# Channel product of a Fourier layer: two units at once in 32-row tiles

## The diff under test

Two neighbouring units go through one call of `channels`. In layers 2 and 3 each unit's product is split into 32x32 tiles: image group `g` goes to columns `g ^ (i + 2k)`, so that the pair fills all sixteen tiles. In layer 1 the raw coordinates are laid out so that a product has 32 rows and 64 columns, eight tiles a pair. In layer 4 a pair is eight products in 64x64 tiles. The permuted images are followed through the buffers: layers 2 and 3 write rows of a pair alternately (`unit_rows`, `z_rows`), `finish` picks another side of `Z`, layer 3's transform over W is cut into four products of 32 weight columns in place of two of 64, with a second table, and its transform over H uses a table with rows reordered. The two tables are two more loads at the start; the raw coordinates come in 8 transfers in place of 16.

```diff
             def channels(n):
-                for i in range(2):
-                    for a in range(2):
+                for k in range(2):
+                    n = 2 * m + k
+                    for i in range(2):
+                        o = bank8(OUT_PAIRS[n % 3] + i)
                         if l == 0:
-                            rows, cols = slice(64 * i, 64 * i + 64), slice(64 * a, 64 * a + 64)
-                            m = mm(bank8(OUT_PAIRS[n % 3] + i)[cols], cw_raw[rows, 128 * (n % 2) + 64 * a:...],
-                                   xr[rows, 512 * (n // 2):512 * (n // 2) + 512]..., start=True, stop=False)
+                            rows = slice(64 * i + 32 * k, 64 * i + 32 * k + 32)
+                            for a in range(2):
+                                cols = slice(64 * a, 64 * a + 64)
+                                ins = mm(o[cols], cw_raw[rows, cols], xr[rows, 512 * m:512 * m + 512]...)
                             continue
-                        rows, cols = (slice(64 * b, 64 * b + 64) for b in (a, a ^ i))
-                        m = mm(bank8(OUT_PAIRS[n % 3] + i)[cols], cw[rows, rows], xcols(n, i)[rows],
-                               start=True, stop=False)
-                m.then_inc(c_ps, 1)
+                        src = unit_rows(l, n)[:, :, HW * i:HW * i + HW]
+                        if l in SIXTEENTHS:                       # layers 2 and 3
+                            for g in range(J):
+                                rows, cols = (slice(32 * b, 32 * b + 32) for b in (g, g ^ (i + 2 * k)))
+                                ins = mm(o[cols], cw[rows, rows], src[rows], start=True, stop=False)
+                            continue
+                        for a in range(2):
+                            rows, cols = (slice(64 * b, 64 * b + 64) for b in (a, a ^ i))
+                            ins = mm(o[cols], cw[rows, rows], src[rows], start=True, stop=False)
+                ins.then_inc(c_ps, 1)
...
             channels(0)
             back_over_h(2)
-            channels(1)
             back_over_h(3)
             for n in range(16):
                 if n < 12:
                     back_over_h(n + 4)
-                if 2 <= n < 15:
+                if n and n % 2 == 0:
                     pe.wait_ge(x_ready, l * 32 + 2 * n - 2)
-                    channels(n + 1)
+                    channels(n // 2)
                 finish(n)
-                if n == 0:
-                    channels(2)
...
+                                if l == 2:                        # transform over W of layer 3
+                                    for b, w in enumerate((over_w, over_w_crossed)):
+                                        p = 64 * e + 32 * b
+                                        m = mm(o[p:p + 32, :, odd], T[u % 2][:, c0 + 2 * b + e:c0 + 128:4],
+                                               w[:, 80 * odd:80 * odd + 80], start=True, stop=True)
```

More of the change, by code:

```diff
@@ L40 @@
 W_MODES = list(range(0, MODES, 2)) + list(range(1, MODES, 2))
+H_ORDER = list(range(0, HW, 2)) + list(range(1, HW, 2))
+SIDE_SWAP, SIXTEENTHS = (0, 3), (1, 2)
 def dft_tables():
@@ L73, in dft_tables @@
             picked[:3, 8 * tt + 2 * q + k2, tt, k2, q] = 1.0
[L74 to L77, removed]
+    copies = np.zeros((128, 2, 2, 32))
+    for odd, i, j, d in np.ndindex(2, 2, J, 3):
+        copies[3 * (j ^ 2 * i) + d, i, odd, 3 * j + d] = 1.0
+    return {"t_over_w": over_w.reshape(128, J * KR), "t_over_w_crossed": over_w[..., ::-1, :].reshape(128, J * KR),
+            "t_over_h": over_h.reshape(128, 4 * KR), "t_over_h_split": over_h[:, H_ORDER].reshape(128, 4 * KR),
             "t_back_h": back_h.reshape(128, 128),
@@ L80, in dft_tables @@
             "t_first_h": over_h.reshape(128, 4 * KR)[:, 0:2 * KR], "t_first_w": first_w.reshape(128, 128),
-            "t_picked": picked.reshape(128, 24), "t_copies": copies.reshape(128, 256),
+            "t_picked": picked.reshape(128, 24), "t_copies": copies.reshape(128, 128),
             "t_quads": np.repeat(np.eye(4), CH, axis=0)}
@@ L109, in build @@
         over_both = arena[:, 0:512]
+        over_w_crossed, over_h_split = take(J * KR), take(4 * KR)
         cwb = take(129)
@@ L156, in build @@
         zero = take(1)
-        cw_raw, cb_raw = take(256), take(2)
+        cw_raw, cb_raw = take(128), take(2)
         used = [0]
@@ L166, in build @@
         xh, Xh, Xraw, first_h, first_w = early(1536), early(960), early(640), early(2 * KR), early(128)
-        picked, copies, lift_rows, lift_t, idle = early(24), early(256), early(128), early(256), early(512)
+        picked, copies, lift_rows, lift_t, idle = early(24), early(128), early(128), early(128), early(512)
         lift_all, lift_w = early(CH), early(768)
@@ L171, in build @@
         xr = x[:, 12288:16384]
-        NCONST = 4
+        NCONST = 6
         consts, biases_loaded, quads_loaded, layer_w = (sem(n) for n in ("consts", "biases_loaded", "quads_loaded", "layer_w"))
@@ L260, in bank8, with unit_rows, z_rows @@
             return ps[:, i, :].rearrange("p (h w) -> p h w", h=8)
-        def xcols(c, i):
-            o, k = divmod(c, 8)
-            return x[:, o * OCT:(o + 1) * OCT].rearrange("p (h i w) -> p i h w", h=HW, i=2)[:, i, 8 * k:8 * k + 8, :]
+        def unit_rows(l, n):
+            pair = x[:, 2048 * (n // 2):2048 * (n // 2) + 2048]
+            if l in SIXTEENTHS:
+                return pair.rearrange("p (r k f) -> p k r f", k=2, f=128)[:, n % 2]
+            return pair.rearrange("p (k r f) -> p k r f", k=2, f=128)[:, n % 2]
+        def z_rows(l, n):
+            first = 16 * (n % 4 // 2)
+            return [first + (2 * h + n % 2 if l in SIXTEENTHS else 8 * (n % 2) + h) for h in range(8)]
         POOL_SPREADS = {n: i + 1 for i, n in enumerate((0, 1, 2, 3, 4, 5, 6, 7, 10, 11, 12, 13, 14, 8, 9))}
@@ L337, in load_raw @@
                 for o in range(OCTS):
[L338 to L342, removed]
+                    first = 12 * (q // 2)
+                    src = t["x"][o, first:first + 12, :].rearrange("r (m k f) -> r k m f", k=2, f=512)[:, q % 2]
+                    dst = xr[32 * q:32 * q + 12, 2048 * o:2048 * o + 2048]
+                    eng.dma_start(dst.rearrange("p (m f) -> p m f", f=512), src).then_inc(xr_loaded, 16)
         def lift_step(n):
@@ L372, in load_v @@
             o, jl, i, jh = qd // 2, qd % 2, m // 2, m % 2
-            p0 = 8 * jh + (4 * o + 2 * i + jl if l else 4 * i + 2 * o + jl)
+            p0 = 8 * jh + (4 * o + 2 * i if l else 4 * i + 2 * o) + (jl ^ i if l in SIXTEENTHS else jl)
             src = S[p0:p0 + 113:16, :].rearrange("p (a f) -> p a f", a=5)
@@ L823, in _ @@
             load_raw(sp)
-            for dst, name in ((back_h, "t_back_h"), (back_w, "t_back_w"), (over_w, "t_over_w"), (over_h, "t_over_h")):
+            for dst, name in ((back_h, "t_back_h"), (back_w, "t_back_w"), (over_w, "t_over_w"), (over_h, "t_over_h"),
+                              (over_w_crossed, "t_over_w_crossed"), (over_h_split, "t_over_h_split")):
                 sp.dma_start(dst, t[name]).then_inc(consts, 16)
@@ L904, in raw_channels @@
                 pe.wait_ge(rows_loaded, 32)
-                mm(bank(RAW_BANK)[:, 0:256], lift_rows[0:12], copies[0:12], start=True, stop=True).then_inc(turned_ps, 1)
+                mm(bank(RAW_BANK)[:, 0:128], lift_rows[0:12], copies[0:12], start=True, stop=True).then_inc(turned_ps, 1)
                 pe.wait_ge(turned_sb, 1)
@@ L908, in raw_channels @@
                 pe.wait_ge(biases_loaded, 16)
-                for odd in range(2):
-                    q = slice(128 * odd, 128 * odd + 128)
-                    mm(bank(RAW_BANK)[:, q], lift_t[:, q], cw, start=True, stop=True)
+                mm(bank(RAW_BANK)[:, 0:128], lift_t, cw, start=True, stop=True)
                 mm(bank(RAW_BANK)[:, 256:258], cw, biases[:, 0:2], start=True, stop=True).then_inc(raw_ps, 1)
@@ L949, in _ @@
                             for odd in range(2):
[L950 to L953, removed]
+                                c0 = odd * 2048 + (2 * k + c) * 128
+                                for e in range(2):
+                                    if l == 2:
[3 more added lines that the diff above has]
+                                                   w[:, 80 * odd:80 * odd + 80], start=True, stop=True)
+                                    else:
+                                        p = 64 * e
+                                        m = mm(o[p:p + 64, :, odd], T[u % 2][:, c0 + e:c0 + 128:2], over_w[:, 80 * odd:80 * odd + 80],
+                                               start=True, stop=True)
                         m.then_inc(y_ps, 1)
@@ L970, in _ @@
                                 m = mm(bank(F2_RING[n % 4])[p:p + 64, 2 * KR * c:2 * KR * c + 2 * KR], Y[:, c0:c0 + 64],
-                                       over_h[:, 2 * KR * ri:2 * KR * ri + 2 * KR], start=ri == 0, stop=ri == 1)
```

(47 more changed lines are left out.)

## The computation

```python
x = coords @ fc0_w + fc0_b                      # 128 images of 64x64, 3 -> 32 channels
x = jnp.transpose(x, (0, 3, 1, 2))
for sw, cw, cb in (...):                        # four layers
    x1 = _spectral_conv(x, sw)                  # rfft2, 20x20 modes mixed over channels, irfft2
    x2 = jnp.einsum('bchw,oc->bohw', x, cw) + cb[None, :, None, None]
    x = _gelu(x1 + x2)
x = jnp.transpose(x, (0, 2, 3, 1))
x = _gelu(x @ fc1_w + fc1_b)
h = (x @ fc2_w + fc2_b)[..., 0]
...                                             # attention and expert layers on h, as a tail
```

## Where the time went without the edit

| what | value |
|---|---|
| time, median of 3 runs | 479.34 us (479.0 to 480.99) |
| span of the profiled execution, slowest core | 475.9 us |
| spans of the eight cores | 469.4 to 475.9 us |
| TensorE matmul busy | 422.7 us (89%) |
| VectorE / ScalarE / GpSimd busy | 268.8 / 198.2 / 210.9 us |
| chain that ended last, by engine | TensorE 64%, VectorE 16%, DMA 6%, issue 5%, ScalarE 5% |
| channel product, layers 2 to 4 (L1033) | 51.9 us busy, 384 matmul records |
| channel product, layer 1 (L1028) | 18.1 us busy, 128 matmul records |

### One profiled run, no edit

How to read it: one execution, slowest core, us unless ns; L and a number is a source line. 1 busy time by engine, 2 the same in 40 slices (tenths; PEclk the granted TensorE clock), 3 DMA queues, 4 the chain that set the end, 5 groups by cost and what they waited for, 6 DMA issues and landing times.

```text
span 475.9 us, 20084 instructions; the slowest of 8 cores (469.4 to 475.9 us)
## 1 busy us (share of the span) xinstructions
PE 422.7 (89%) x9361; PEld 297.2 (62%) x9361; DVE 268.8 (56%) x446; ACT 198.2 (42%) x289; POOL 210.9 (44%) x119
## 2 busy tenths in 40 slices
PE   5698899989989987999899999988988887969992
PEld 2564588989746677995567889736861112436571
DVE  3363669766565869274669756564510005874567
ACT  0260345770114465510244770113458885514531
POOL 1757079965634995746179965200000004330021
PEclk9689999999999999999999999999999999879988
DMA  8522300010350000104300010161000000000000
GB/s 178 119 72 86 112 5 5 11 30 3 86 168 5 4 10 3 32 6 128 124 4 4 10 30 4 30 215 65 4 4 1 1 3 0 0 0 1 1 0 23
DMA packets 10547, 18.88 MB, mean 40 GB/s; under 512 B 4536, under 2 KB 6112, under 8 KB 10336
## 3 DMA queue, kind: packets, MB, share of 16 engines
q1 hardware_dynamic: 7984, 16.22, 11.6%
q10 hardware_dynamic: 2384, 1.36, 1.3%
q0 software_dynamic: 96, 0.02, 0.2%
HBM read 10.78 MB, written 0.26 MB: 23 GB/s over the span
## 4 chain that ended last, share of the span: by engine, by line
PE 64%; DVE 16%; DMA 6%; issue 5%; ACT 5%; SPq 2%; ACTq 1%; DVEq 0%
PE ps L1048 13%; PE ps L970 8%; PE ps L1033 8%; PE ps L1018 6%; PE ps L952 6%; PE ps L1002 5%; ACT arena L1170 4%; PE ps L1098 4%; DVE arena L1260 4%; DMA modes<-modes 3%; PE ps L1028 2%; DVE arena L1188 2%; DVE arena L307 2%; SPq L376 2%; DMA arena<-fc_w 2%
## 5 line engine op out<-in xcount | busy, mean ns | idle before, releaser
L1163 ACT ACTIVATE arena<-ps,arena 128x1024 f32<-128x1024 f32 x64 | 71.3, 1115 | 124.5 <-PE ps L1048 124.5
L1260 DVE STREAM_TRANSPOSE arena<-ps 128x512 f32<-128x512 f32 x128 | 82.8, 692 | 68.5 <-PE ps L1018 68.3
L307 POOL TENSOR_TENSOR modes<-arena 128x1024 f32<-128x1024 f32 x36 | 86.7, 2449 | 46.8 <-ACT arena L1163 44.6
L1048 PEld LDWEIGHTS ps<-arena 64*64 64x64 f32 x4096 | 79.9, 135 | 35.1 <-issue 29.2
L1048 PE MATMUL ps<-arena 64*64 64x64 f32 x4096 | 78.4, 220 | 7.6 <-issue 5.2
L952 PE MATMUL ps<-arena 128*64 128x80 f32 x1536 | 56.8, 237 | 6.7 <-DVE arena L1188 5.7
L952 PEld LDWEIGHTS ps<-arena 128*64 128x64 f32 x1536 | 55.5, 141 | 7.7 <-DVE arena L1188 6.2
L1018 PE MATMUL ps<-modes,arena 40*64 40x320 f32 x512 | 48.7, 436 | 5.1 <-DMA modes<-modes 2.9
L1148 ACT ACTIVATE modes<-ps 128x320 f32<-128x320 f32 x96 | 45.7, 482 | 15.7 <-PE ps L952 10.2
L1033 PE MATMUL ps<-arena 64*64 64x512 f32 x384 | 51.9, 590 | 0.0
L363 POOL TENSOR_TENSOR arena<-arena 128x1024 f32<-128x1024 f32 (+1 forms) x30 | 43.0, 1463 | 15.6 <-DMA arena<-sw 9.4
(11 more groups left out here) (162 smaller groups left out, 499.3 us busy)
## 6 DMA issues: line engine op xcount, KB each, us to landing
modes<-modes SPq DMA_DIRECT2D x56, 100.0 KB
arena<-sw SPq DMA_DIRECT2D x8, 640.0 KB, 5.1
arena<-tail_w SPq DMA_DIRECT2D x1, 1804.5 KB, 8.2
arena<-sw SPq DMA_DIRECT2D x4, 320.0 KB, 4.0
modes<-modes ACTq DMA_DIRECT2D x8, 100.0 KB
arena<-x SPq DMA_DIRECT2D x16, 48.0 KB
arena<-x ACTq DMA_DIRECT2D x2, 192.0 KB, 5.3
arena<-x SPq DMA_DIRECT2D x2, 192.0 KB, 7.4
```

Of the source, the lines that this page charges most:

```text
L307: ops.tensor_tensor(fold_buffer(u, q).rearrange("p (h w) -> p h w", w=32), src[:, 0], src[:, 1], ALU.subtract if odd else ALU.add).then_in ...
L1048: m = mm(bank(OUT_PAIRS[n % 3] + i)[cols, 64 * h:64 * h + 64], z_row(n // 4, a ^ i, z0)[q], back_w[q, q], start=False, stop=h == 7)
L1163: nc.scalar.activation(dst, src, ACT.Gelu, bias=cb if l else cb_raw[:, 0:1]).then_inc(x_ready, 2)
L1260: nc.vector.transpose(z_place(half, jh, jl, oh), bank(z_banks(n)[jh])).then_inc(z_sb, 1)
```

## Forecast, written ahead of the run

TensorE was taken to set the pace in the output stages of layers 1 to 3, with the transposes' loop limiting the gain. About 5 us gained less 1 in layer 3's transform over W gave 4 saved: 475.5 us, 470.5 to 480.0.

## Timing with the edit

The kernel now needs 6.0% more time.

| | before | after |
|---|---|---|
| time, median | 479.36 us | 507.8 us |
| spans of the eight cores | 469.4 to 475.9 us | 492.0 to 504.3 us |

The ratio is 1.0602, with a 95% interval of 1.0554 to 1.065: 28 us slower, where 4 us faster was forecast. Ratios are of undisturbed runs; of the reordered kernel with half of the instructions four of eleven runs, and the profiled execution on core 6, were disturbed in their clock, so its time is the median of the other seven, and stage times are medians over the eight cores.

The account below looks back on a forecast made before the run.

Parts of the forecast that it names:

- TensorE's columns and the loop with VectorE set the pace: Output stages, layers 1 to 3: TensorE sets the pace; each transform over H waits for earlier transposes, closing in about 2.2 us.
- A pair falls from 4.7 to 4.55 us: Output stages, layers 1 to 3: even unit 2.35 us, odd one waits until 2.2; gain 1 us in a layer.
- The last four units of a stage gain 1.2 us: End of output stages, layers 1 to 3: no loop, gain twice 0.86 us, some 0.5 of it lost to the Gelu.
- The shorter start of a stage: Start of each output stage, layers 1 to 3: gives about 0.5 us.
- The forecast's own terms: Layers 1 to 3: gains of 2 to 3 us a layer, less 0.5 a layer for staggered starts; about 5 us in all.
- Layer 3's transform over W becomes 1 us longer: Layer 3: twice the instructions with half the weight columns turn 18.9 us into 1 us more if issue limits it.
- Half a microsecond a layer for the staggered start: Channel product, layers 1 to 3: 32 small instructions start staggered and the next need all tiles; 0.5 us a layer lost.
- The case named as the strongest against it: Staggered pair product 1.4 us or more, pairs 5.1, layer 3's transform 2 us more: about 482 us; slower by over 0.5%: 0.14.

Follow-up runs that it names:

- the reordered kernel with half of the instructions: Changed kernel, odd unit's transform over H right after the pair's channel product, back-transform over W as 16 products of 128 columns, not 32 of 64: 481.94 us, ratio 1.0006.

## Review

### Why the prediction was wrong

**What happened.** The kernel became 6.0% slower (479.4 to 507.8 us). There are two causes. The four output stages grew by 13.9 us together, because working in pairs leaves TensorE idle for VectorE's transposes: such waits rose from 3.9 to 12.3 us, beside 4.2 us for the pair's own product and 1.6 for the Gelu. The stretch of layer 3's transform over W grew from 19.4 to 27.9 us, because its halved products use TensorE's instructions faster than they arrive.

**TensorE's columns and the loop with VectorE set the pace: right, but incomplete.** There is a third limit close by. A unit of 80 matmul records in 2.36 us uses 128 records, 256 instructions, in 3.78 us, and blocks of that size arrived every 3.45 to 4.1. With the back-transform over W done in half as many instructions of twice the columns, the kernel before became 2.0% faster (ratio 0.980, 0.974 to 0.987), a good half of it from stops that went. The Trainium skill, page "Runtime: NRT & Kernel Launch", section "Instruction fetch mechanics", says that instructions stream in blocks of 16 KiB or 256 instructions; the trace agrees, with stops after every 128 records that end 1.25 to 1.55 us after a packet of 16,384 bytes. The same section calls the fetch hidden by the pace of issue; here it is not, with 1.0 to 1.6 us of stop in each block, and the measurement decides.

**A pair falls from 4.7 to 4.55 us: failed, it rose to 5.2.** This is the step that turned the sign. The loop was foreseen: a transform over H waits for the transposes of the one before, a loop that closes in 2.2 us. But the even unit, the one that carries the pair's product, was put at 0.53 + 0.86 + 0.96 = 2.35 us. It took 0.77 + 1.24 + 1.19, 3.24 with the gap: the sixteen tiles together took 1.24 us, and its neighbours lost their overlap with it and with each other. With only 32 of each 64 rows multiplied in the kernel before, at equal columns and records, every unit took 0.32 us more, for two changes of tile form. The Trainium skill, page "TensorEngine Tiling (Array Packing)", section "Key Properties", says that a change of tiling mode drains the array; that 0.32 us agrees with it. The odd unit then took about 2.0 us, so a pair took 5.2. In the forecast the even unit overran the loop by 0.15 us; in the run it overran it by a microsecond, in which VectorE had nothing to transpose.

**The last four units of a stage gain 1.2 us: failed.** They were to take two pair products of 0.86 us, 0.5 for the Gelu and four back-transforms over W, 6.1 us. Layers 1 to 3 took 7.6, 9.1 and 8.2 us. In layer 2 a pair's product took 1.16 us or more, and the trace shows waits of 0.28 us for the product, 0.33 for the Gelu and 0.25 for instructions. Against before, with its fourth product of 0.86 us counted in, that is a gain of 0.4 us in layer 1 and a loss of 0.3 to 0.5 in layers 2 to 4. The shorter start of a stage came out about as forecast, 0.1 to 0.6 us in layers 1 to 3. The forecast's own terms, 1 + 1.2 + 0.5 - 0.5 us in each of three layers, give 6.6 us and not the 5 it used; that slip did not decide anything.

**Layer 4 was left out of the sum.** The prediction counted three layers of pairs. Layer 4 is paired too, in the old tiles, with nothing to gain: a pair went from 4.7 to 5.83 us and the stage from 45.5 to 51.1. With the units one by one again it took 45.3.

**Layer 3's transform over W becomes 1 us longer: failed, it was 8.5.** The prediction asked how fast single records issue, and there it was on the safe side: 128 ran in 2.45 us, 19 ns each. It did not ask whether 1,024 of them could be delivered at that pace. With the old width of 64 columns put back alone, the changed kernel fell from 6.0 to 3.5% slower than the kernel before (499.2 us) and the stretch to 19.4 us. Work put into the stops shortened them from 1.64 to 0.49 us on one core, whose blocks stayed at 4.0 us.

**Half a microsecond a layer for the staggered start: too little.** No run shows a staggered start by itself; the product in sixteen tiles took 1.24 us where 0.86 was assumed, 3 us over the eight pairs of a layer. **The case named as the strongest against it,** pairs of 5.1 us and 2 us more in layer 3's transform, had the right mechanism and nearly the right pair (5.2). It came to 482 us only because the last four units and the start still gained 1.7 us a layer in it, layer 4 was missing, and layer 3's transform was put at 2 of its 8.5 us.

**What the causes rest on.** That the fetch stops TensorE is shown by the packets: every stop in layer 3's transform over W ends just after one. That pairing makes TensorE wait is shown in layer 4, where taking the pairs apart gave 5.8 us back. In layers 1 to 3 moving the odd unit's transform over H ahead shortened the pair to 4.66 us, as the loop demands, but left the sum of the stages where it was, with idle time that nothing in the profile released up from 6.1 to 12.0 us. Half of the instructions at equal columns then took 24 us off (ratio 1.0006, level with before). The small tiles were thus paid for in instructions and waits, and the columns they saved were not the limit. How the 13.9 us divide among waits, changes of tile form, the lower clock (an estimated 2.6 us a core) and instructions is not shown layer by layer. Not tried: the changed kernel in its own order with half of the instructions, so how much supply alone would give back there stays open. So does layer 2's mixing, 1.2 us longer.

### What to carry to other kernels

Count the instructions of a dense stretch against the time it takes. If 256 of TensorE's (128 matmul records) last less than about 4 us, it is near the limit of arrival measured here, and a tile split that saves columns but adds instructions can lose. Before grouping work to fill the array, lay the group into the loop of the other engines: the longest stretch between two hand-overs counts, not the mean. A unit's product issued one unit ahead hides its end; one issued just ahead of its user does not. And check that every user of a changed function, here layer 4, shares its gain.

### What was not expected of the hardware

- Blocks of 256 TensorE instructions arrived every 3.45 to 4.1 us when asked for without pause, though a block's packet mostly took only 0.9 to 1.4 us. TensorE restarted 1.25 to 1.55 us after the packet's end. The profile shows a late block as idle time released by "issue", or hidden in a product that takes 2.13 in place of 1.16 us.
- Only the first block or two of a dense stretch ran ahead: after an output stage with half of its back-transform's instructions, 247 records ran before the first stop, and 119 after a dense one.
- A change of tile form and back, 64x64 to 32x64 or 32x32, cost 0.32 us, whether 8 or 16 records lay between.
- A float32 record in 128x64 tiles followed the last in 30.8 ns with 40 columns and in 35.5 with 80; in 128x32 tiles with 80 columns in 19.1.
